# One comparison for the keys of eight visits, kept interleaved

**Trace summary.** The page is one execution under the profiler, slowest core; times in us unless marked ns, Lnnn a source line. Parts: engine busy times, 40 slices in busy tenths (PEclk is TensorE's granted clock), DMA queues, the critical chain, the costliest instruction groups (busy, mean ns, idle before and its releaser), DMA issues.

```text
span 3631.6 us, 53171 instructions
## 1 busy us (share of the span) xinstructions
PE 2704.0 (74%) x17714; PEld 2091.0 (58%) x17715; DVE 1737.7 (48%) x5040; ACT 934.8 (26%) x2523; POOL 1740.1 (48%) x1739
## 2 busy tenths in 40 slices
PE   2554677999988668888845877777777676877677
PEld 0023466777887547777734655566555555655556
DVE  7877889987776600000072333333333333333336
ACT  6221134556666500000011111122111111211111
POOL 3642223445555143444306555565556565655550
PEclk9995589999999978999967888888888888888888
DMA  7012012233343244444321222211121222111222
GB/s 271 26 48 73 10 76 84 86 121 123 129 160 143 96 138 155 164 173 177 113 96 57 60 61 59 62 56 55 59 62 60 60 60 61 59 52 59 62 59 47
DMA packets 120008, 324.35 MB, mean 89 GB/s; under 512 B 42594, under 2 KB 79303, under 8 KB 113335
## 3 DMA queue, kind: packets, MB, share of 16 engines
q10 hardware_dynamic: 6624, 147.72, 10.1%
q0 software_dynamic: 57616, 96.07, 9.6%
q1 hardware_dynamic: 55593, 78.37, 6.5%
HBM read 200.50 MB, written 121.53 MB: 89 GB/s over the span
## 4 chain that ended last, share of the span: by engine, by line
PE 48%; DVE 19%; issue 12%; another core or an unknown queue 12%; DVEq 4%; ACT 3%; POOL 1%; DMA 1%; ACTq 0%; SPq 0%; POOLq 0%
PE ps_feat L857 10%; PE ps_node L857 10%; DVE region_c L1621 6%; PE ps_sum L965 5%; PE ps_pre L958 3%; DVE region_c L1616 3%; PE ps_extra L1003 3%; PE ps_pre L845 2%; PE ps_node L987 2%; PE ps_node L991 2%; DVEq L1794 2%; PE ps_extra L845 2%; PE ps_feat L991 2%; PE ps_feat L987 2%
## 5 line engine op out<-in xcount | busy, mean ns | idle before, releaser
L594 POOL DMA_INDIRECT rows<-table,idx x1088 | 1044.5, 960 | 996.6 <-DVE agg L1775 354.1
L616 POOL DMA_INDIRECT permuted<-edge_rows_of,slot_of_edge x544 | 555.2, 1021 | 711.8 <-ACT region_a L1123 447.7
L857 PE MATMUL ps_feat<-region_a,region_b 128*128 128x256 bf16 x3528 | 481.1, 283 | 52.2 <-issue 51.9
L1621 DVE TENSOR_SCALAR region_c<-iota_key,region_c 128x196 bf16<-128x196 f16 (+1 forms) x2432 | 514.1, 289 | 0.0
L857 PE MATMUL ps_node<-region_a,region_b 128*128 128x256 bf16 x3528 | 474.3, 279 | 29.9 <-issue 27.8
L857 PEld LDWEIGHTS ps_feat<-region_a,region_b 128*128 128x128 bf16 x3528 | 353.8, 101 | 122.4 <-issue 66.3
L1603 DVE TENSOR_TENSOR rows<-rows,ps_pre 128x512 f32<-128x512 f32 x256 | 175.4, 685 | 495.3 <-remote 229.8
L857 PEld LDWEIGHTS ps_node<-region_a,region_b 128*128 128x128 bf16 x3528 | 349.9, 100 | 95.7 <-issue 37.6
L1175 ACT ACTIVATE rows<-rows 128x512 f32<-128x512 f32 x256 | 161.3, 630 | 846.1 <-DVE rows L1603 620.6
L965 PE MATMUL ps_sum<-onehot,rows 128*128 128x64 f32 x2048 | 314.4, 304 | 12.7 <-ACT rows L1175 9.0
L965 PEld LDWEIGHTS ps_sum<-onehot,rows 128*128 128x128 f32 x2048 | 295.3, 220 | 32.1 <-issue 23.9
(11 more groups left out here) (246 smaller groups left out, 3485.5 us busy)
## 6 DMA issues: line engine op xcount, KB each, us to landing
counts<-region_a ACTq DMA_DIRECT2D x24, 3136.0 KB
region_a<-counts ACTq DMA_DIRECT2D x22, 3136.0 KB
rows<-table,idx POOLq DMA_INDIRECT x1088
region_a<-attr_t_in SPq DMA_DIRECT2D x64, 256.0 KB
permuted<-region_b SPq DMA_DIRECT2D x17, 833.0 KB, 23.3
region_a<-permuted SPq DMA_DIRECT2D x17, 833.0 KB
edge_rows_of<-edge_cols_in POOLq DMA_DIRECT2D x16, 578.0 KB
permuted<-edge_rows_of,slot_of_edge POOLq DMA_INDIRECT x544
```

The source lines that it names most:

```text
L594: nc.gpsimd.indirect_dma_start(rows[:, s, j * D:(j + 1) * D], None, tables[n], bass.IndirectOffsetOnAxis(ap=idx[:, h, k:k + 1], axis=0),). ...
L616: nc.gpsimd.indirect_dma_start(permuted, bass.IndirectOffsetOnAxis(ap=slot_of_edge[:, r * RT + k:r * RT + k + 1], axis=0), edge_rows_of[:, ...
L857: ins = mm(strip_bank(buf), parts[:, h, k], counts[buf][:, h], start=(h == 0 and k == 0), stop=(h == SB - 1 and k == PARTS - 1), skip_grou ...
L1621: ins = v.tensor_scalar(hot_key[:, u % 2, j, 0:n], iota_key[:, 0:n], visit_keys[:, at:at + 1], None, ALU.is_equal)
```

**Timings so far.**

- time, median of 3 (lowest, highest): 3660.44 us (3642.42, 3664.44)
- profiled execution: time, span: 3633.39 us, 3631.6 us
- TensorE busy over the span: 2704.0 us, 74%
- VectorE busy over the span: 1737.7 us, 48%
- ScalarE, GpSimd busy over the span: 934.8 us, 1740.1 us
- key comparisons, line 1621, 333.8 to 1199.6 us: 2,432 instructions, busy 513.9 us
- granted TensorE clock, mean: 0.866

**Computes.**

```
h   = x @ W
deg = segment_sum(ones, dst);  dinv = rsqrt(deg)        # self loops included
msg = h[src] * (dinv[src] * dinv[dst])[:, None]
out = segment_sum(msg, dst) + b
```

**Change tried.** The eight key comparisons of a unit become one comparison of two 16-bit operands: a table of key numbers repeated eight times side by side, and the eight visits' keys, repeated along the key axis. The result lies interleaved, key by key and visit by visit within a key, so each visit's moving operand is at every eighth bf16 element, a step of 16 bytes. Its width is the largest key count of the unit. Keys are kept as 16-bit floats instead of 32-bit, clamped to plus or minus 1024 when they are copied from PSUM, and the tile that holds the one-hots is laid out anew. The stationary operand and its step are as before.

```diff
@@ -45,6 +45,7 @@
 SEGS = SW // SEG
 BANKS = 4
 UNIT = 8
+SIDE = 8
 ROW = 16
 
 
@@ -204,18 +205,18 @@
 
         dst_rel = sb("dst_rel", [P, NT])
 
-        at_lo, at_src, at_key = VB * P, VB * P * 3 // 2, VB * P * 3 // 2 + P * UNIT
-        region_c = sb("region_c", [P, at_key + UNIT * KEYS])
-        visit_keys = region_c[:, 0:at_lo]
+        at_lo, at_src, at_key = VB * P // 2, VB * P, VB * P + P * UNIT
+        region_c = sb("region_c", [P, max(at_key + UNIT * KEYS, NB * D)])
+        visit_keys = region_c[:, 0:at_lo].bitcast(F16)
         visit_lo = region_c[:, at_lo:at_src].bitcast(BF16)
         hot_src = region_c[:, at_src:at_key].bitcast(BF16).rearrange("p (k s u) -> p k s u", k=2, u=UNIT)
-        hot_key = region_c[:, at_key:].bitcast(BF16).rearrange("p (k u n) -> p k u n", k=2, u=UNIT)
+        hot_key = region_c[:, at_key:at_key + UNIT * KEYS].bitcast(BF16).rearrange("p (k g n i) -> p k g n i", k=2, n=KEYS, i=SIDE)
 
         HB = SB * RT
         follows = visit_lo[:, 0:HB]
         block_iota = region_c[:, at_src:at_key].bitcast(BF16)[:, 0:HB]
-        block_hot = [region_c[:, at_key:].bitcast(BF16)[:, j * HB:(j + 1) * HB] for j in range(2)]
-        block_upto = [region_c[:, at_key:].bitcast(BF16)[:, 2 * HB:3 * HB], visit_keys.bitcast(BF16)[:, 0:HB]]
+        block_hot = [region_c[:, at_key:at_key + UNIT * KEYS].bitcast(BF16)[:, j * HB:(j + 1) * HB] for j in range(2)]
+        block_upto = [region_c[:, at_key:at_key + UNIT * KEYS].bitcast(BF16)[:, 2 * HB:3 * HB], region_c[:, 0:at_lo].bitcast(BF16)[:, 0:HB]]
         assert VB * P >= HB and 2 * P * UNIT >= HB and 2 * UNIT * KEYS >= 3 * HB
         messages_of = region_c[:, 0:NB * D].rearrange("p (b d) -> p b d", d=D)
         visit_plan = sb("visit_plan", [P, 2, VB], I32)
@@ -251,7 +252,7 @@
         onehot = sb("onehot", [P, 2, TC, CW])
         onehot_x = sb("onehot_x", [P, TC, P])
         iota_x = sb("iota_x", [P, P])
-        iota_key = sb("iota_key", [P, KEYS], F16)
+        iota_key = sb("iota_key", [P, KEYS, SIDE], F16)
         iota_units = sb("iota_units", [P, P, UNIT], BF16)
         zero_bf = sb("zero_bf", [P, P], BF16)
 
@@ -842,7 +843,7 @@
                     u, j = at // UNIT, at % UNIT
                     if j == 0:
                         pe.wait_ge(C["hot"], u + 1)
-                    ins = mm(bank[:, part * n:part * n + n], hot_src[:, u % 2, :, j], hot_key[:, u % 2, j, 0:n], start=(k == 0),
+                    ins = mm(bank[:, part * n:part * n + n], hot_src[:, u % 2, :, j], hot_key[:, u % 2, j // SIDE, 0:n, j % SIDE], start=(k == 0),
                              stop=(k == SPLITS[w][part] - 1), skip_group_check=True)
                     at += 1
                     if at in MARKED:
@@ -1244,7 +1245,7 @@
             dve.sem_inc(rows_reduced, 1)
             dve.wait_ge(loaded, 16 * N_LOADS)
             v.tensor_copy(iota_bf[:], iota)
-            v.tensor_copy(iota_key[:], key_iota)
+            v.tensor_copy(iota_key[:], key_iota.unsqueeze(2).to_broadcast([P, KEYS, SIDE]))
             v.tensor_copy(iota_units[:], iota.unsqueeze(2).to_broadcast([P, P, UNIT]))
 
             def by_block(a):
@@ -1615,11 +1616,11 @@
                         hold(C["built"], built_at((u - 1) * UNIT))
                     v.tensor_tensor(hot_src[:, u % 2], iota_units[:],
                                     visit_lo[:, None, u * UNIT:(u + 1) * UNIT].to_broadcast([P, P, UNIT]), ALU.is_equal)
-                    for j in range(UNIT):
-                        at = u * UNIT + j
-                        n = KEYS_OF_VISIT[at] if at < len(KEYS_OF_VISIT) else KEYS
-                        ins = v.tensor_scalar(hot_key[:, u % 2, j, 0:n], iota_key[:, 0:n], visit_keys[:, at:at + 1], None, ALU.is_equal)
-                    ins.then_inc(C["hot"], 1)
+                    n = max(KEYS_OF_VISIT[u * UNIT:(u + 1) * UNIT])
+                    keys = visit_keys[:, u * UNIT:(u + 1) * UNIT].rearrange("p (g i) -> p g i", i=SIDE)
+                    v.tensor_tensor(hot_key[:, u % 2, :, 0:n], iota_key[:, None, 0:n].to_broadcast([P, UNIT // SIDE, n, SIDE]),
+                                    keys[:, :, None, :].to_broadcast([P, UNIT // SIDE, n, SIDE]), ALU.is_equal
+                                    ).then_inc(C["hot"], 1)
 
             def add_strip(strip, buf, uses):
 
@@ -1724,7 +1725,7 @@
             for b in range(VB):
                 dve.wait_ge(visits_turned, b + 1)
                 v.tensor_copy(visit_lo[:, b * P:(b + 1) * P], ps_sum[b % 2][:, 0:P])
-                v.tensor_copy(visit_keys[:, b * P:(b + 1) * P], ps_sum[b % 2][:, P:2 * P]).then_inc(visits_copied, 1)
+                v.tensor_scalar(visit_keys[:, b * P:(b + 1) * P], ps_sum[b % 2][:, P:2 * P], 1024.0, -1024.0, ALU.min, ALU.max).then_inc(visits_copied, 1)
             dve.wait_ge(visits_copied, VB)
             link(v.memset(row_sums, 0.0))
             dve.sem_inc(sums_cleared, 1)
```

**Estimate beforehand.** VectorE was taken to pace visits of 196 keys, TensorE those of 392. About 100 us lost on wide visits and 15 on the last 512, less 35 gained, made 80 more, less some overlap: 3735 us, range 3590 to 3810.

**Outcome.** New time over old: 1.2134, so slower.

The kernel after the change takes 4424.22 us (median of 10 runs, 4401.41 to 4439.51) against 3641.24 us of the kernel before (10 runs, 3631.6 to 3664.44): the ratio is 1.2134, with a 95% interval from 1.21 to 1.2169. That is 783 us more. The profiled execution has a span of 4429.2 us.

The account below looks back on a forecast made before the run.

Parts of the forecast that it names:

- the price of a column: TensorE's moving operand at every eighth element: some 0.35 ns a column more, 0.14 us for 392 keys, 0.07 for 196.
- the sum: Whole stage: wide visits about 100 us later, last 512 about 15, first 1,050 about 35 gained; together 80 more, less overlap.
- The comparison of 3,136 elements: VectorE, eight visits of 392 keys: about 2.0 us against 1.94 us for eight comparisons, so no gain there.
- The rival: TensorE's moving operand streams stepped as fast as contiguous, narrow visits stop waiting: about 3590 us; faster by over 1% given 0.25.
- the first 1,050 visits: Narrow visits, 131 units: VectorE's 70 us saved pays for TensorE's 73 us, partly in idle time; about 35 us gained.

**Why the prediction was right in direction and wrong in size.**

The forecast was 3735 us, slower by about 75 us; the kernel took 4424.22 us, slower by 783 us. The cause that it named, a price for TensorE's stepped read, was the right one; the size of that price was not.

The main cause of the outcome is that TensorE's moving operand, read at every eighth bf16 element (16 bytes), streams at 1.77 ns a column, where a contiguous one streams at 0.42 ns. With the comparison as the change makes it, but TensorE reading the same columns side by side, the kernel took 3588.61 us, 2.8% less than the 3695.44 us of the kernel before run beside it; with the old eight comparisons and only the step put in, it took 4718.69 us against the same 3695.44 us, and a visit of 392 keys took 0.70 us as after the change (VectorE's own stepped writes slowed that kernel further).

**The step that failed: the price of a column.** The prediction took the difference of two load times, 145 ns for a stationary operand read at every eighth element and 100 ns for a contiguous one, as 0.35 ns a column, and put the same on the moving operand: "a visit of 392 keys costs 0.14 us more and one of 196 keys 0.07 us". Measured were 0.53 and 0.26 us more, nearly four times as much: about 1.35 ns a column more instead of 0.35. A load of weights and a stream of columns don't pay the same for a step: the load of 128 columns at every eighth element still took about 145 ns after the change, while 196 streamed columns with the same step took 350 ns, against 90 ns contiguous.

**What that makes of the sum.** The prediction put 229 us of work on TensorE (120 for the wide visits, 36 and 73 for the narrow). By the measured steps the visits need 1562 x 0.35 + 864 x 0.69 = 1143 us after against 1562 x 0.09 + 864 x 0.165 = 283 us before: 860 us more. Before, TensorE's visits and its 3,369 contiguous matmuls at 0.108 us (six in 0.82 us, less a record's 0.28 us, over five steps) came to 647 us of an 866 us stage. So some 220 us were waits, gaps and, until 470 us, a clock at half; after, nearly all of that room was filled.

**A term that was missing: the clock.** While TensorE ran the stepped visits the mean granted clock was 0.52 between 334 and 720 us and 0.51 between 850 and 1290 us, where the kernel before had 0.50 until 470 us and 0.98 to 1.00 in every window from 550 us on. The stepped visits lose little by that (0.70 against 0.68 us), but the contiguous matmuls between them step at 0.21 instead of 0.11 us. The windows of those matmuls alone after the change (length, PE busy and count, PEld, clock, DMA):

```profile
334.00:720.00 386.00, 85.00 (x351) 47.50 (x351) 0.52 0.10 33
...
850.00:1290.00 440.00, 167.51 (x667) 91.69 (x667) 0.51 0.09 35
```

These 1,018 matmuls at 0.10 us more cost about 100 us; this part is worked out from the rows, and no run separates it from the step. After the change that makes 1143 us of visits, 364 us of contiguous matmuls at 0.108 us and these 100 us, 1607 us of work, for a TensorE that was busy in 1643 of the stage's 1648 us. About 40 us of room are left of the 220, so 860 + 100 - 180 = 780 us more, against 782 us by which the stage grew. The 180 comes out of the two stage lengths, so this last agreement is no test; that the work fills the stage is.

**VectorE was read rightly.** The comparison of 3,136 elements was put at about 2.0 us and took 1.78 us, that of 1,568 at 1.0 us and took 0.97 us. The rival, a moving operand that streams at any step like a contiguous one, was priced at 3590 us, 70 us under the 3660 us then known for the kernel before. With the contiguous read the kernel took 107 us less than the kernel before run beside it (3588.61 against 3695.44 us), and with two visits interleaved, where the step costs almost nothing, 98 us less. That 3590 and 3588.61 nearly agree is chance: the kernel before took 35 us more beside those runs than the prediction started from. It was the assumption about the step that didn't hold, not the price of what came with it.

**Which engine paces the stage.** The prediction let the first 1,050 visits gain, since VectorE paced them. At 0.35 us a visit TensorE paces these too: it was busy 147.5 of 150 us between 550 and 700 us, and VectorE waited for it.

The Trainium skill, in "Advanced Engine Details and Errata", section "Memory Cachelines", says that SBUF has lines of 16 bytes, that a different line for each access is penalised, and that at least two hits on a line are needed to absorb the latency. The runs fit the first two: at a step of 16 bytes a column cost 1.77 ns against 0.42 ns, and at three steps about 1.8 ns were paid for each 16 bytes. On the third they show that two hits were not enough: at a step of 8 bytes, two columns to a line, a column still cost 0.88 ns, twice the contiguous 0.42 ns; only four to a line (0.45 ns) were nearly free.

**What to carry to other kernels.**

Before an operand is interleaved to please the engine that writes it, price the step at the engine that reads it, on the same kind of read: here TensorE's moving operand was nearly free at a step of 4 bytes, twice as dear at 8 bytes and four times at 16. Interleave as little as the writer needs: two visits side by side gave VectorE the same 0.97 and 1.78 us as eight, and that kernel took 0.9746 of the time before. A term borrowed from a neighbouring instruction (a load for a stream) should widen the range, for the error here was in one such term, multiplied by 2,426 visits.

**What had not been expected of the hardware.**

- A TensorE that shows busy 150 of 150 us can be granted half its clock: 0.50 between 850 and 1000 us with stepped visits of 392 keys, 1.00 between 1400 and 1600 us with two instead of three such visits to a window. With a step of 8 bytes it was busy 971 of 986 us at 0.98.
- A stream at every eighth element cost nearly the same time at either clock (0.70 us for 392 columns at 1.2 GHz, 0.68 us at 2.4 GHz), so it isn't TensorE's clock that sets it. A contiguous stream did follow the clock: 196 columns took 0.09 us at 2.4 GHz, and 0.165 us at 1.2 GHz (eight in 1.53 us near 400 us in the kernel before, less a record's 0.37 us, over seven steps).
- VectorE's write pays for a step too: with the eight comparisons writing every eighth element, one of 392 keys stepped at 0.91 us where a dense one stepped at 0.245 us, while a single comparison that writes the same interleaved bytes in order took 1.78 us for all eight. Beside those stepped comparisons GpSimd's indirect transfers took up to 7.9 us instead of about 1 us; why was not tried.
